# FFN stacks of a macaron block: scores and their exponentials kept in PSUM until the division, with another order of steps

**Profiler page.** One profiled execution on the slowest core, in us unless ns is written; L12 is line 12 of the kernel. 1 busy time (PEld: TensorE's weight loads), 2 busy tenths in 40 slices (PEclk: granted clock), 3 DMA queues, 4 the chain that ended last, 5 costly groups with the idle time before them and its releaser, 6 DMA issues.

```text
span 4980.5 us, 198564 instructions
## 1 busy us (share of the span) xinstructions
PE 4250.6 (85%) x64016; PEld 2893.4 (58%) x64016; DVE 4506.0 (90%) x17659; ACT 3679.1 (74%) x8185; POOL 2962.3 (59%) x4309
## 2 busy tenths in 40 slices
PE   6999999999999966666666666579999999999998
PEld 4776767666666643333333333357676676767666
DVE  6999989898999979999999999879999899989998
ACT  4666666676766769999999999656666666666676
POOL 4655656555565537777777777555565555656554
PEclk8999999999999965555555555589999999999999
DMA  4234343434333321111111111133433334343433
GB/s 130 79 108 103 88 120 83 120 88 111 98 101 101 88 70 48 52 49 51 50 50 51 49 52 48 35 91 101 114 86 103 97 101 112 87 119 84 120 93 84
DMA packets 209960, 425.16 MB, mean 85 GB/s; under 512 B 32938, under 2 KB 63232, under 8 KB 208068
## 3 DMA queue, kind: packets, MB, share of 16 engines
q1 hardware_dynamic: 209860, 423.68, 31.2%
HBM read 313.20 MB, written 110.36 MB: 85 GB/s over the span
## 4 chain that ended last, share of the span: by engine, by line
DVE 29%; PE 27%; issue 4%; ACT 3%; DVEq 1%; POOL 0%; ACTq 0%; POOLq 0%
DVE arena L1181 15%; DVE arena L1188 9%; PE rings L573 8%; PE rings L584 4%; PE psM L651 3%; PE psX L604 3%; PE psX L634 2%; DVE arena L1071 2%; PE psM L677 2%; PE psM L686 1%; DVE arena L1069 1%; DVE arena L1037 1%; PE rings L616 1%; ACT arena L953 1%; PE psX L597 1%
## 5 line engine op out<-in xcount | busy, mean ns | idle before, releaser
L447 POOL TENSOR_TENSOR arena<-arena 128x512 f32<-128x512 f32 x784 | 976.3, 1274 | 882.8 <-DVE arena L1037 882.8
L953 ACT ACTIVATE arena<-arena 128x32 f32<-128x32 f32 x4096 | 1318.6, 322 | 66.6 <-DVE arena L1188 43.1
L573 PE MATMUL rings<-wqkv,arena 128*128 (+1 forms) x2400 | 1167.8, 610 | 8.8 <-ACT xres L812 7.5
L1037 DVE TENSOR_TENSOR arena<-rings,rope_tab 128x512 f32<-128x512 f32 x1600 | 993.6, 683 | 199.7 <-ACT arena L833 198.0
L455 POOL TENSOR_TENSOR arena<-arena 128x1024 f32<-128x1024 f32 x392 | 738.4, 1905 | 586.6 <-DVE arena L1010 586.3
L812 ACT ACTIVATE arena<-rings 128x512 f32<-128x512 f32 x806 | 440.0, 596 | 527.9 <-PE rings L584 458.0
L833 ACT ACTIVATE arena<-rings 128x512 f32<-128x512 f32 x800 | 478.6, 598 | 261.0 <-PE rings L573 249.3
L749 PE MATMUL rings<-arena 4*128 (+1 forms) x516 | 314.0, 710 | 386.1 <-DVE arena L1188 379.2
L573 PEld LDWEIGHTS rings<-wqkv,arena 128*128 128x128 f32 x2400 | 414.9, 191 | 332.0 <-issue 302.6
L523 POOL TENSOR_TENSOR arena<-arena 128x128 f32<-128x128 f32 x1024 | 422.0, 433 | 189.6 <-ACT arena L953 176.6
L1181 DVE SCALAR_TENSOR_TENSOR arena<-arena,rings 128x33 f32<-128x33 f32 x2049 | 490.1, 239 | 28.3 <-ACT arena L953 27.3
(11 more groups left out here) (142 smaller groups left out, 7468.9 us busy)
## 6 DMA issues: line engine op xcount, KB each, us to landing
arena<-v_dram SPq DMA_DIRECT2D x784, 256.0 KB, 4.8
v_dram<-v_al SPq DMA_DIRECT2D x200, 512.0 KB, 2.9
arena<-kq_dram SPq DMA_DIRECT2D x516, 128.0 KB, 2.5
wqkv<-in_ffn_Wqkv SPq DMA_DIRECT2D x13, 1536.0 KB
wo<-in_ffn_Wo SPq DMA_DIRECT2D x52, 128.0 KB
w<-in_ffn_W SPq DMA_DIRECT2D x13, 341.0 KB
kq_dram<-arena SPq DMA_DIRECT2D x16, 256.0 KB, 2.8
arena<-kq_dram SPq DMA_DIRECT2D x129, 16.0 KB
```

Source lines behind the costliest of these rows:

```text
L447: ins = pool.tensor_tensor(dst[:, :, a:a + h], dst[:, :, a:a + h], src[:, :, h - a:DH - a], ALU.add)
L573: pe.matmul(bank if name != "v" else bank.rearrange("p (k d) -> p k d", d=DH), xs[:, b, :], w, start=True, stop=True).then_inc(done[name, ...
L953: act.activation(hist[:, s, g, 0:RN], arg[:, g, :], ACT.Tanh, scale=betas[:, s // BLOCK, 0, g, s % BLOCK:s % BLOCK + 1]).then_inc(state, 1)
L1037: ins = dv.tensor_tensor(dst[:, b, at:at + BANK].rearrange("p (h d) -> p h d", d=DH), src, tab, ALU.mult)
```

**Starting point.**

| | before |
|---|---|
| median of 3 runs | 4980.58 us (4978.38 to 4983.95) |
| profiled execution | 4982.92 us, span 4980.5 us |
| busy share of the span: PE / DVE / ACT / POOL | 85% / 90% / 74% / 59% |
| mean granted TensorE clock | 0.846 |

**Task.**

```python
def local_attention(q, k, v):        # 16 heads of 64, windows of 32
    ...
    sim = jnp.einsum('bhwie,bhwje->bhwij', bq, bk2) * QK_SCALE
    sim = jnp.where(mask, -jnp.finfo(sim.dtype).max, sim)
    attn = jax.nn.softmax(sim, -1)
    out = jnp.einsum('bhwij,bhwje->bhwie', attn, bv2)
    return out.reshape(b, h, n, d)
...
for i in range(DEPTH):               # DEPTH = 6
    x = attn_layer(shift_tokens(x), Wqkv[i], q_scale[i], k_scale[i], Wo[i]) + x
    x = ffn_layer(shift_tokens(x), ln_g[i], ln_b[i], W1[i], b1[i], W2[i], b2[i]) + x
```

**Modification.** In the step max, the scores minus their maximum are written back to psX, in place, where before they went to the SBUF tile sm in the order of the heads. The exponential then works in place in psX, the sums are taken from psX, and only the division writes sm, with the reordering of the heads that the subtraction did before. The scores of batch 1 and the products of batch 0 therefore wait for prob instead of max, and the wait for pturn of the previous iteration moves from max to prob. The lists of steps of all five engines are reordered.

```diff
 PE_ORDER = [
-    ("wo", 0, 0), ("turn_q", 0, 1), ("q", 0, 2), ("cent", 0, 0), ("turn_k", 0, 1), ("var", 0, 0), ("k", 0, 2),
-    ("score", 0, 1), ("turn_k", 1, 1), ("bc", 0, 0), ("turn_q", 1, 1), ("v", 0, 2), ("score", 1, 1),
-    ("v", 1, 2), ("up", 0, 0), ("k", 1, 2), ("pturn", 0, 1), ("up", 1, 0), ("pv", 0, 1), ("q", 1, 2),
-    ("pturn", 1, 1), ("up", 2, 0), ("pv", 1, 1), ("down", 0, 0)]
+    ("wo", 0, 0), ("turn_k", 0, 1), ("turn_q", 0, 1), ("q", 0, 2), ("score", 0, 1), ("cent", 0, 0),
+    ("turn_q", 1, 1), ("k", 0, 2), ("turn_k", 1, 1), ("var", 0, 0), ("k", 1, 2), ("v", 1, 2), ("score", 1, 1),
+    ("bc", 0, 0), ("pturn", 0, 1), ("v", 0, 2), ("q", 1, 2), ("up", 1, 0), ("up", 0, 0), ("pturn", 1, 1),
+    ("pv", 0, 1), ("up", 2, 0), ("pv", 1, 1), ("down", 0, 0)]
 ACT_ORDER = [
-    ("oout", 1, 0), ("xcopy", 0, 2), ("tout_q", 0, 1), ("sq_q", 0, 2), ("csq", 0, 0), ("tout_k", 0, 1),
-    ("sq_k", 0, 2), ("diag", 0, 0), ("tout_k", 1, 1), ("tout_q", 1, 1), ("exp", 0, 1), ("xb", 0, 0),
-    ("vout", 0, 2), ("vout", 1, 2), ("sq_k", 1, 2), ("pout", 0, 1), ("exp", 1, 1), ("gelu", 0, 0),
-    ("oout", 0, 1), ("sq_q", 1, 2), ("pout", 1, 1), ("gelu", 1, 0), ("gelu", 2, 0)]
+    ("xcopy", 0, 2), ("tout_k", 0, 1), ("tout_q", 0, 1), ("sq_q", 0, 2), ("csq", 0, 0), ("tout_q", 1, 1),
+    ("sq_k", 0, 2), ("exp", 0, 1), ("tout_k", 1, 1), ("sq_k", 1, 2), ("diag", 0, 0), ("vout", 1, 2),
+    ("pout", 0, 1), ("exp", 1, 1), ("xb", 0, 0), ("vout", 0, 2), ("sq_q", 1, 2), ("gelu", 0, 0),
+    ("gelu", 1, 0), ("pout", 1, 1), ("oout", 0, 1), ("gelu", 2, 0), ("oout", 1, 1)]
 DVE_ORDER = [
-    ("res", 0, 0), ("rot_q", 0, 2), ("eps", 0, 0), ("sum_q", 0, 2), ("rot_k", 0, 2), ("max", 0, 1),
-    ("xn", 0, 0), ("sum_k", 0, 2), ("prob", 0, 1), ("max", 1, 1), ("rot_k", 1, 2), ("prob", 1, 1), ("g", 0, 0),
-    ("sum_k", 1, 2), ("sum_q", 1, 2), ("g", 1, 0), ("g", 2, 0), ("chain", 0, 2), ("rot_q", 1, 2),
+    ("res", 0, 0), ("rot_q", 0, 2), ("max", 0, 1), ("rot_k", 0, 2), ("eps", 0, 0), ("prob", 0, 1),
+    ("rot_k", 1, 2), ("max", 1, 1), ("xn", 0, 0), ("sum_k", 0, 2), ("prob", 1, 1), ("sum_q", 1, 2),
+    ("sum_q", 0, 2), ("g", 0, 0), ("g", 1, 0), ("sum_k", 1, 2), ("g", 2, 0), ("chain", 0, 2), ("rot_q", 1, 2),
     ("xres", 0, 0)]
 POOL_ORDER = [
-    ("add_k", 0, 1), ("add_q", 0, 1), ("add_k", 1, 1), ("rtab", 0, 2), ("nrm_q", 0, 1), ("nrm_k", 0, 1),
-    ("nrm_k", 1, 1), ("add_q", 1, 1), ("pow", 0, 0), ("nrm_q", 1, 1)]
+    ("rtab", 0, 2), ("add_k", 1, 1), ("add_q", 0, 1), ("add_k", 0, 1), ("nrm_k", 0, 1), ("nrm_q", 0, 1),
+    ("add_q", 1, 1), ("nrm_q", 1, 1), ("nrm_k", 1, 1), ("pow", 0, 0)]
 SP_ORDER = [
-    ("win", 0, 1), ("save", 0, 2), ("win", 1, 1), ("save", 1, 2)]
+    ("save", 0, 1), ("save", 1, 2), ("win", 0, 1), ("win", 1, 2)]
...
@@ def score(ph, i, b, n, half): @@
                 else:
-                    await_(pe, "max", 0, ph, i)
+                    await_(pe, "prob", 0, ph, i)
...
@@ def pv(ph, i, b, n, half): @@
                 if b == 0:
-                    await_(pe, "max", 1, ph, i)
+                    await_(pe, "prob", 1, ph, i)
...
@@ def soft(ph, i, b, half, n): @@
                 await_(act, "max", b, ph, i)
-                act.activation(sm[:, b, :, :], sm[:, b, :, :], ACT.Exp).then_inc(done["exp", b], 1)
+                act.activation(psX[:, :], psX[:, :], ACT.Exp).then_inc(done["exp", b], 1)
...
@@ def top(ph, i, b, half, n): @@
                 await_(dv, "score", b, ph, i)
-                await_(dv, "pturn", b, ph, i - 1)
-                scores = psX[:, :].rearrange("p (e k j) -> p e k j", e=2, j=2 * WIN)
-                link(dv.tensor_reduce(mx[:, b, :], psX[:, :].rearrange("p (h j) -> p h j", j=2 * WIN), AX_X, ALU.max))
-                dv.tensor_tensor(sm[:, b, :, :].rearrange("p (k e) j -> p e k j", e=2), scores,
-                                 mx[:, b, :].rearrange("p (e k) -> p e k", e=2).unsqueeze(3).broadcast_to([P, 2, PAIRS, 2 * WIN]),
+                scores = psX[:, :].rearrange("p (h j) -> p h j", j=2 * WIN)
+                link(dv.tensor_reduce(mx[:, b, :], scores, AX_X, ALU.max))
+                dv.tensor_tensor(scores, scores, mx[:, b, :].unsqueeze(2).broadcast_to([P, HEADS, 2 * WIN]),
                                  ALU.subtract).then_inc(done["max", b], 1)
 
             def prob(ph, i, b, half, n):
                 await_(dv, "exp", b, ph, i)
-                link(dv.tensor_reduce(rl[:, b, :], sm[:, b, :, :], AX_X, ALU.add))
+                await_(dv, "pturn", b, ph, i - 1)
+                link(dv.tensor_reduce(rl[:, b, :], psX[:, :].rearrange("p (h j) -> p h j", j=2 * WIN), AX_X, ALU.add))
                 link(dv.reciprocal(rl[:, b, :], rl[:, b, :]))
-                dv.tensor_tensor(sm[:, b, :, :], sm[:, b, :, :], rl[:, b, :].unsqueeze(2).broadcast_to([P, HEADS, 2 * WIN]),
+                dv.tensor_tensor(sm[:, b, :, :].rearrange("p (k e) j -> p e k j", e=2),
+                                 psX[:, :].rearrange("p (e k j) -> p e k j", e=2, j=2 * WIN),
+                                 rl[:, b, :].rearrange("p (e k) -> p e k", e=2).unsqueeze(3).broadcast_to([P, 2, PAIRS, 2 * WIN]),
                                  ALU.mult).then_inc(done["prob", b], 1)
```

**Predicted.** The prediction took TensorE as the nearest bound. About 0.55 us saved less 0.35 us of new holes gave about -0.2 us per iteration, times 96: -20 us, so 4960 us, range 4895 to 5045.

**Outcome.** New time over old: 1.0161, so slower.

The changed kernel takes 5061.98 us (5055.43 to 5067.18, 3 runs) against 4980.58 us: ratio 1.0161, 95% interval 1.0141 to 1.0180. It is 81 us slower, outside the predicted range of 4895 to 5045.

A forecast was written before the change was run, and what follows sets the result against it.

The forecast's parts named there:

- the nearest bound: In the two FFN stacks, TensorE was taken as closest to limiting: busy 1405 of 1450 us, VectorE 1308.
- a faster second division: Second batch's division, no longer reading SBUF scores: VectorE saves up to 0.75 us, about 0.55 us can reach TensorE.
- new waits: New holes at the second scores, second transposes and before the last product: about 0.35 us together per iteration.
- the row that this was read from: TensorE's hole before the transposes of the probabilities: projection ends near 4027.3, transposes begin at 4027.84.
- The way to the other side: VectorE's chain through both softmaxes, unhidden by TensorE, sets the period: 34.4 us, 5030 us; slower by over 0.2%: chance 0.36.

**Why the prediction was wrong: the new lists were taken as nearly free.**

The prediction named TensorE as the nearest bound, credited the change with up to 0.55 us per iteration for a faster second division, charged 0.35 us for new waits, and forecast 4960 us. The time was 5062 us.

**The main cause.** The new lists of steps cost 166 us by themselves: with the new lists and the old softmax in SBUF the kernel took 5144.9 us, against 4978.6 us for the kernel before on the same chip. The in-place softmax is no cost in these lists: putting it in brings 5144.9 down to 5062.0 us. The net is +81 us. In that kernel with the new lists alone, VectorE's wait before the rotation of q was 2.63 us, against 1.08 us before the change: 1.55 us, where an iteration of an even layer of the second stack grew by 1.44 us.

**What was right: the cheaper division.** The division of the second batch's probabilities reads its scores from PSUM in place of SBUF: 1.97 us before, 1.22 us after, though GpSimd's additions still run beside it (4101.13 to 4108.54). The prediction let only 0.55 us of it reach TensorE, 53 us in all; the row that this was read from shows 0.31 us of idle time on TensorE there. The change of softmax was worth more in the new lists, 83 us between the runs with and without it. The second division explains 79 of them if it lies on the round of waits that sets the period, as the timeline has it: 96 x (2.04 - 1.22). The Trainium skill, "GPSIMD Engine Reference", section "Specifications", says that GpSimd's SBUF interfaces are shared with VectorE and that instructions of VectorE with two SBUF inputs contend for them. The trace agrees: with both inputs in SBUF the division took 1.97 us beside GpSimd's work (with the new lists alone 2.04 us) and 1.23 us where GpSimd was idle (4051.15), and with the large input in PSUM it took 1.22 us beside GpSimd's additions.

**The step that failed: 0.35 us for the new waits.** The prediction charged the new waits with 0.35 us per iteration, judged from three places on TensorE: the second batch's scores, its transposes of the probabilities, and the last product. In the changed kernel TensorE's idle time at these places is none, 0.23 and 0.22 us, so the estimate was fair for them; the cost lies elsewhere. The lists alone moved the even layers' period from 33.85 to 35.38 us, 1.5 us. The prediction looked at the middle of the iteration and not at its seam, where VectorE's next rotation of q starts. There VectorE was idle 1.08 us before the change and 2.63 us after. The new lists put q's projection behind the transposes of both k and q, and GpSimd normalizes k before q, two operations in 3.77 us, where one of 1.9 us stood ahead of the transposes of q before. From GpSimd's first normalization to the rotation of q the way grew from 5.00 to 6.69 us. That these two steps are the reason is read from the timeline. No run undid them alone, and since the first scores need both transposes, it stays open how much a different order there would give back.

**The bound was the wrong one.** TensorE is 95% busy in the changed kernel's second stack, yet taking away 0.86 us of its work per iteration, half of the v projection of one batch, left the period at 34.39 us (5058.5 against 5062.0 us). The timeline shows a round of waits through several engines instead. It runs from the rotation of q through VectorE's two softmaxes to the end of the second division (19.3 us, 0.29 of them a wait), to VectorE's third gate, which waits for batch 0's product, the last up projection and its Gelu (4.7 us), over that gate and the norm chain to GpSimd (3.8 us), and over GpSimd's normalizations, TensorE's transposes and q's projection back to the rotation of q (6.7 us): 34.5 us, the period. For the kernel before, no work was taken away from TensorE, so whether TensorE bound that one stays open.

**A part of it is batch 0's product, which the in-place softmax forces behind the second division.** Leaving out half of that product, 1.0 us of TensorE, gave back only 0.31 us per iteration (5017.7 us). Moving all of it ahead in the variant with the new lists and the softmax in SBUF also gave back 0.31 us per iteration (5093.6 against 5144.9 us). In both, VectorE's wait before the third gate fell by that much, from 0.55 to 0.24 us, and TensorE's transposes of q then waited 0.35 us for GpSimd: TensorE came earlier, and the rest of the round did not.

**What the prediction left out: the table load.** In odd layers ScalarE loads a table (1.28 us) right ahead of the first exponential. Before, it stood there too: VectorE's sums waited 0.92 us for the exponential, but the later rotation of k then no longer waited its 0.72 us, and odd layers took only 0.19 us longer. After the change they take 0.57 us longer. With Identity in place of Gelu, so that no loads were needed and the gate of the feed-forward was another, the changed kernel took 5037.3 us, 25 us less, and both kinds of layers took 34.4 to 34.5 us. If the 0.19 us are the load's price before, which no run tested, its part in the slowdown is about 48 x 0.38 = 18 us. The Trainium skill, "ScalarE: Activation LUTs", section "What ACT_TABLE_LOAD costs", gives about 1283 ns for the load, as the trace has it, and a further 1380 ns of draining; this trace shows no such gap: from the end of the activation ahead of the load (4236.87) to the exponential (4238.18) are 1.31 us.

**The way to the other side.** The prediction named one chain of VectorE through both softmaxes as the strongest way to a slower kernel, with a period of 34.4 us and 5030 us. The even layers came out at 34.39 and 34.47 us. That chain is indeed over half of the round, 19.3 us with only 0.29 us of waiting. The match of the period is partly luck, though: VectorE did not become the bound, it waits 3.48 us in each iteration, and 2.63 us of that at the seam, of which the prediction says nothing. What lifted the total above 5030 and out of the range is the odd layers at 34.96 to 35.04 us.

**What was ruled out.** Fetching both windows of v before the saves, so that no product could wait for them, changed nothing (5063.0 us). The in-place softmax with the old lists took 5951 us (one run), with waits of 4.31 and 3.70 us for the divisions. So the new lists do avoid most of what the longer occupation of psX costs there; of what is left, the runs show the place of batch 0's product.

**What to carry to other kernels.**

When a change reorders the steps of a pipeline over several engines, follow one whole round, from a step to the same step of the next iteration, through every engine, and take its length; a 95% busy engine need not be the bound, and a saving or a cost counts only on that round. Look at the seam between iterations as closely as at the steps that the change is about. A cost that a later wait used to take up, such as a table load ahead of an exponential, must be priced anew when the order of the steps changes.

**What the runs showed of the hardware.**

VectorE's subtraction of 128x1024 float32 in place in PSUM took 1233 ns, as much as from PSUM to SBUF (1225 ns), and the exponential from PSUM to PSUM took 1011 ns against 1059 ns from SBUF to SBUF. A table load of 1.28 us was followed by its activation after 0.02 us. A division of 128x1024 float32 with both inputs in SBUF took 1.23 us with GpSimd idle and 1.97 us beside GpSimd's work.
